# Attention and MLP layers on one core: room for all groups' shifted tokens, and the exponential ahead of the squares of k

**Trace summary.** One profiled execution on the slowest core, in us unless ns is written; L12 is line 12 of the kernel. 1 busy time (PEld: TensorE's weight loads), 2 busy tenths in 40 slices (PEclk: granted clock), 3 DMA queues, 4 the chain that ended last, 5 costly groups with the idle time before them and its releaser, 6 DMA issues.

```text
span 3725.6 us, 119896 instructions
## 1 busy us (share of the span) xinstructions
PE 3341.5 (90%) x45750; PEld 2753.9 (74%) x45750; DVE 3071.8 (82%) x4961; ACT 1972.9 (53%) x3751; POOL 2756.3 (74%) x1891
## 2 busy tenths in 40 slices
PE   4666999997999997999997999997999997999997
PEld 3555788876788876788876788876788876788876
DVE  4887999985999985999984999984999984999985
ACT  2333566653566653566653566653566653566653
POOL 2334888883888883888883888883888883888882
PEclk8887999999999999999998999999999999999998
DMA  1001000001000001000001000001000001000001
GB/s 39 8 7 32 7 4 5 4 6 49 8 4 5 4 6 46 11 4 5 4 6 46 11 4 5 4 6 45 11 4 5 4 6 46 11 4 5 4 7 43
DMA packets 147822, 50.12 MB, mean 13 GB/s; under 512 B 124828, under 2 KB 146208, under 8 KB 146976
## 3 DMA queue, kind: packets, MB, share of 16 engines
q1 hardware_dynamic: 147744, 48.93, 5.2%
HBM read 21.75 MB, written 2.10 MB: 6 GB/s over the span
## 4 chain that ended last, share of the span: by engine, by line
PE 52%; DVE 16%; ACT 14%; issue 8%; SPq 3%; DMA 3%; POOL 2%; DVEq 1%; ACTq 0%; POOLq 0%
PE banks L623 33%; PE banks L757 9%; PE banks L746 6%; DVE t L1087 6%; ACT prob L536 6%; ACT sq L532 5%; DMA fxs<-xf 3%; ACT sq L528 3%; POOL frs L457 1%; PE banks L677 1%; DVE fst L1180 1%; SPq L288 1%; DVE x_l L994 1%; DVE x_p L1192 1%; PE banks L721 1%
## 5 line engine op out<-in xcount | busy, mean ns | idle before, releaser
L419 POOL TENSOR_TENSOR rinv<-rinv,neghalf 128x16 f32<-128x16 f32 x384 | 1124.1, 2927 | 32.1
L429 POOL TENSOR_TENSOR qk<-t,rinv 128x1024 f32<-128x1024 f32 x384 | 732.1, 1906 | 30.1
L528 ACT ACTIVATE sq<-banks 128x512 f32<-128x512 f32 x384 | 230.1, 599 | 982.5 <-PE banks L623 982.5
L623 PE MATMUL banks<-wqkv_hi,xs_hi 128*128 128x512 f32 (+1 forms) x1536 | 595.7, 388 | 47.7 <-DVE t L1087 20.0
L1072 DVE TENSOR_TENSOR t<-banks,tab 128x1024 f32<-128x1024 f32 x384 | 470.1, 1224 | 140.5 <-ACT sq L532 140.3
L623 PE MATMUL banks<-wqkv_hi,xs_lo 128*128 128x512 f32 (+1 forms) x1536 | 524.1, 341 | 0.1
L623 PE MATMUL banks<-wqkv_lo,xs_hi 128*128 128x512 f32 (+1 forms) x1536 | 523.7, 341 | 0.0
L411 POOL TENSOR_TENSOR sq<-sq 128x512 f32<-128x512 f32 x384 | 493.0, 1284 | 25.1 <-ACT sq L532 18.2
L1078 DVE TENSOR_TENSOR banks<-banks,tab 128x1024 f32<-128x1024 f32 x384 | 469.5, 1223 | 0.2
L1087 DVE TENSOR_TENSOR t<-banks,t 128x1024 f32<-128x1024 f32 x384 | 467.4, 1217 | 1.0
L757 PE MATMUL banks<-ident,qk 128*128 128x128 f32 x3072 | 437.8, 280 | 10.6 <-POOL qk L429 10.6
(11 more groups left out here) (122 smaller groups left out, 6273.4 us busy)
## 6 DMA issues: line engine op xcount, KB each, us to landing
wcur<-in_L_ffn_Wqkv_dram SPq DMA_DIRECT2D x6, 1536.0 KB, 6.3
xc<-xf SPq DMA_DIRECT2D x193, 32.0 KB
xc<-xf SPq DMA_DIRECT2D x386, 15.8 KB
fxs<-xf SPq DMA_DIRECT2D x48, 128.0 KB
fxs<-xf SPq DMA_DIRECT2D x96, 63.0 KB
wcur<-in_L_ffn_Wo_dram SPq DMA_DIRECT2D x6, 512.0 KB, 7.4
xr<-in_x_dram SPq DMA_DIRECT2D x4, 512.0 KB, 6.2
ctxs<-in_ctx_dram SPq DMA_DIRECT2D x32, 64.0 KB, 1.7
```

The source lines that it names most:

```text
L419: pool.tensor_tensor(rinv[:, k, :, :], rinv[:, k, :, :], neghalf[:, :].rearrange("p (a b) -> p a b", a=2), ALU.pow).then_inc(S("a_rinv"), 1)
L429: pool.tensor_tensor(qk[:, k, :, :, :], t1[:, k, :, :, :], rinv[:, k, :, :].unsqueeze(3).to_broadcast([P, 2, HH, DH]), ALU.mult).then_inc( ...
L528: act.activation(sq[:, k, 0, :, :], src[:, 0, :].rearrange("p (h d) -> p h d", d=DH), ACT.Square).then_inc(S("a_sq_q"), 1)
L623: return pe.matmul(dst, a, b, start=start, stop=stop, skip_group_check=True)
```

**Timings so far.**

| | before |
|---|---|
| median of 3 runs | 3730.93 us (3730.53 to 3731.66) |
| profiled execution: its time | 3727.74 us |
| profiled execution: its span | 3725.6 us |
| granted TensorE clock, mean | 0.961 |
| TensorE busy (PE) | 3341.5 us, 90% |
| VectorE busy (DVE) | 3071.8 us, 82% |
| ScalarE busy (ACT) | 1972.9 us, 53% |
| GpSimd busy (POOL) | 2756.3 us, 74% |

**Computes.**

```python
def shift_tokens(t):
    a, s = jnp.split(t, 2, -1)
    s = jnp.pad(s, ((0, 0), (1, 0), (0, 0)))[:, :-1]
    return jnp.concatenate([a, s], -1)

def attn_layer(x, Wqkv, qs, ksc, Wo):
    ...
    q = l2norm(q) * qs
    k = l2norm(k) * ksc
    ...
    q = q * cos * scale + rotate_half(q) * sin * scale
    inv = 1.0 / scale
    k = k * cos * inv + rotate_half(k) * sin * inv
    out = local_attention(q, k, v)      # softmax over a window of keys
    out = out.transpose(0, 2, 1, 3).reshape(b, n, INNER)
    return out @ Wo

def ffn_layer(x, g, bln, W1, b1, W2, b2):
    mu = x.mean(-1, keepdims=True)
    var = ((x - mu) ** 2).mean(-1, keepdims=True)
    xn = (x - mu) / jnp.sqrt(var + 1e-05) * g + bln
    hg = xn @ W1 + b1
    a, gate = jnp.split(hg, 2, -1)
    return a * jax.nn.gelu(gate, approximate=False) @ W2 + b2

for i in range(DEPTH):                  # DEPTH = 6
    x = attn_layer(shift_tokens(x), Wqkv[i], q_scale[i], k_scale[i], Wo[i]) + x
    x = ffn_layer(shift_tokens(x), ln_g[i], ln_b[i], W1[i], b1[i], W2[i], b2[i]) + x
```

**Change tried.**

`fxs` gets room for all 32 tiles. Its memory is shared with buffers that only the cross-attention uses (`xpT`, `xv`, `wx`, `wxT`), and so the rows that must be zero are cleared after the cross-attention. The SyncE program issues a group's load during the attention, as soon as the residual of its tiles is written, and the last two groups behind the last tile; `load_scales` moves into the attention too, and `load_attn` behind the group loads. On ScalarE, the step takes the exponential ahead of the squares of k.

```diff
-        wx = sb("wx", [P, 4, DM])
-        wxT = sb("wxT", [P, 4, DM])
+        wide = sb("wide", [P, TILES * DM])
+        fxs = wide[:, :].rearrange("p (t d) -> p t d", d=DM)
+        xpT = wide[:, 0:2 * XG * P].rearrange("p (k j q) -> p k j q", k=2, q=P)
+        xv = wide[:, 2 * XG * P:3 * XG * P].rearrange("p (k b j g d) -> p k b j g d", k=4, b=2, g=2, d=XD)
+        wx = wide[:, 3 * XG * P:3 * XG * P + 4 * DM].rearrange("p (n d) -> p n d", n=4)
+        wxT = wide[:, 3 * XG * P + 4 * DM:3 * XG * P + 8 * DM].rearrange("p (n d) -> p n d", n=4)
...
             def shifted_group(l, g):
 
-                hold(sp, S("f_xn"), l * GROUPS + g)
-                token_shifted(lambda p, d: fxs[p, :, d],
+                hold(sp, fxs_loaded, (l * GROUPS + g) * 16 * PARTS)
+                hold(sp, S("a_res"), l * OUTS + 2 * GT * g + 2 * GT + 1)
+                token_shifted(lambda p, d: fxs[p, bass.ds(GT * g, GT), d],
                               lambda p, d: xf[p, bass.ds(GT * g + 1, GT), d], fxs_loaded)
...
                 load_mlp_weights(l)
-                with sp.Fori(3, TILES) as t:
+                with sp.Fori(3, 2 * GT) as t:
                     shifted_tile(l, t)
-                hold(sp, S("a_res"), l * OUTS + 2 * GT + 1)
-                shifted_group(l, 0)
+                hold(sp, S("tab_crossed"), l + 1)
+                hold(sp, S("tab_direct"), l + 1)
+                load_scales(l if last else l + 1)
+                with sp.Fori(0, GROUPS - 2) as g:
+                    shifted_group(l, g)
+                    for t in range(GT):
+                        shifted_tile(l, GT * g + 2 * GT + t)
+                shifted_group(l, GROUPS - 2)
+                shifted_group(l, GROUPS - 1)
                 if not last:
                     hold(sp, S("a_y"), (l + 1) * OUTS)
                     load_attn(l + 1)
-                hold(sp, S("tab_crossed"), l + 1)
-                hold(sp, S("tab_direct"), l + 1)
-                load_scales(l if last else l + 1)
-                hold(sp, S("a_res"), (l + 1) * OUTS)
-                with sp.Fori(1, GROUPS) as g:
-                    shifted_group(l, g)
...
-            hold(sp, S("shifted_cleared"), 2)
+            hold(sp, S("shifted_cleared"), 3)
...
-            for shifted in (xc[:, :], fxs[:, :, :]):
-                pool.memset(shifted, 0.0).then_inc(S("shifted_cleared"), 1)
+            pool.memset(xc[:, :], 0.0).then_inc(S("shifted_cleared"), 1)
...
             rstd_out(TILES - 1)
+            pool.wait_ge(S("x_out"), TILES)
+            for row in (0, SEQ):
+                pool.memset(fxs[row:row + 1, :, DM // 2:DM], 0.0).then_inc(S("shifted_cleared"), 1)
+            pool.wait_ge(S("shifted_cleared"), 3)
...
                     squares_q(l, s + 4, k % 2)
-                if within(i, k, 4):
-                    squares_k(l, s + 4, k % 2)
                 if k in waiting:
                     waiting[k]()
                 if within(i, k, 1):
                     exps(n + 1)
+                if within(i, k, 4):
+                    squares_k(l, s + 4, k % 2)
                 act.wait_ge(S("a_otr"), n)
```

More of the change, by code:

```diff
@@ L128, in gated_flamingo_kernel @@
         xk = xb("k", [P, 2, P])
-        xv = xb("v", [P, 4, 2, XG, 2, XD])
         xnm = xb("nm", [P, XH])
@@ L133, in gated_flamingo_kernel @@
         xrl = xb("rl", [P, 2, XH])
-        xpT = xb("pT", [P, 2, XG, P])
         xo = xb("o", [P, DM])
@@ L145, in gated_flamingo_kernel @@
         xs_lo = sb("xs_lo", [P, 2, XW], fp32r)
-        fxs = sb("fxs", [P, GT, DM])
         scales = sb("scales", [P, 4, DH])
@@ L1179, in stats_tokens @@
                     for t in range(GT):
-                        m = dve.bn_stats(fst[:, t, :], fxs[:, t, :])
+                        m = dve.bn_stats(fst[:, t, :], tile_of(fxs, GT * g + t))
                     m.then_inc(S("f_st"), 1)
@@ L1191, in norm_tokens @@
                     for t in range(GT):
-                        m = dve.tensor_scalar(fxn[:, t, :], fxs[:, t, :], fmv[:, t, 0:1], frs[:, t:t + 1],
+                        m = dve.tensor_scalar(fxn[:, t, :], tile_of(fxs, GT * g + t), fmv[:, t, 0:1], frs[:, t:t + 1],
                                               ALU.subtract, ALU.mult)
```

**Forecast.** Six layers of 64 attention steps were taken as bound by one ring of VectorE, ScalarE and TensorE, about 7 us a step. Sum: 3731 + 270 - 75 + 4 = 3930 us, between 3870 and 3975 us.

**Outcome.** Run time went up by 4.6%.

The kernel after takes 3902.07 us (median of 4 runs, 3897.72 to 3905.65), against 3730.73 us before: a ratio of 1.0458 [1.044, 1.0477], 171 us slower. The profiled execution has a span of 3899.7 us, 174 us more than before.

What follows compares the result with a forecast made beforehand.

Steps and rivals of the forecast that it cites:

- The shift of the rotary product: In each attention step, VectorE's rotary product starts 0.93 us later, waiting for the squares of k; the exponential only 0.08 us earlier.
- The slack ahead of the residual: In the attention step, VectorE's 0.20 us wait for TensorE absorbs delay; a step grows about 0.75 us, about 270 us over 360.
- The start of the MLP: Between attention and MLP, group 1 statistics start about 11 us earlier a layer because the tokens are already there.
- The ring over groups: In the MLP, TensorE is busy 48.62 of 51.00 us, so at most 2.4 us more a layer is gained.
- The delay at the start: Before layer 0, clearing the first row of each sequence adds about 4 us, an estimate.
- The strongest way to the other side: Other waits in the attention step absorb VectorE's longer wait, leaving only the MLP gain: about 3655 us; faster by over 0.2%: 0.06.

**Why the prediction was right, and which of its terms were mis-sized.**

**What set the time.** The main cause is the order on ScalarE. VectorE subtracts the row maximum from the scores and then, in its fixed order, begins a rotary product that waits for the squares of k. With the exponential ahead, the squares of k cannot start before the subtraction has ended and the exponential is issued. VectorE stood idle 1.25 us a step instead of 0.34 us, 487.9 us in all instead of 140.5. The order alone, put into the kernel before, made it 3986.5 us from 3730.9, so it costs 256 us; the room for all groups alone made it 3642.7 us, so it gains 88 us; both together are the measured 171 us within 4 us.

That VectorE takes no other work into this wait by itself was tested: with the sum of squares moved ahead of the rotary product, into the wait, the changed kernel fell from 3902.1 to 3790.6 us. The Trainium skill, page "PSUM — Partial Sum Buffer", section "Engine vs sequencer instructions", says that "ScalarE/VectorE/GpSimdE queues are strict FIFO". The trace agrees: before the move, the sum of squares, whose input GpSimd had finished at 658.99, started at 666.75, only after the wait of 1.25 us and the product.

**The shift of the rotary product: right.** The forecast was 0.93 us later, with the exponential only 0.08 us earlier. Measured from the start of the subtraction, in one step, it is 0.91 us later and the exponential 0.10 us earlier. Over the 360 steps that have both operations, the rotary product starts 1.96 us behind the subtraction with the order alone, against 1.01 us before: 0.95 us later on average.

**The slack ahead of the residual: too small.** The forecast let a step absorb 0.20 us, the idle time that VectorE showed ahead of the residual. That leaves 0.73 us, which it rounded up to 0.75 us a step, 270 us in all. In the step read before, the residual started 1.42 us after the second product (664.52 to 665.94); in the step read after, where it waits for nothing, 1.13 us (667.34 to 668.47). So the slack there was 0.29 us: an operation of 1.22 us lets the next start about 0.09 us before its own record ends, and the idle column does not count that. The second product before:

```profile
664.52 1.22 DVE L1078 TENSOR_TENSOR banks<-banks,tab 128x1024 f32<-128x1024 f32 x1
```

Over the 360 steps this distance fell from 1.40 to 1.13 us on average, so a step absorbed 0.27 us, not 0.20, and grew by 0.68 us (7.17 to 7.85 us), 245 us in all. With the order alone the kernel lost 256 us; the rest lies outside these steps.

**The start of the MLP: right.** About 11 us a layer were expected, since the tokens of group 1 would already be there. In layer 0 the statistics of group 1 began 11.65 us after the last residual before (844.85 to 856.50) and 0.21 us after it now (893.65 to 893.86): 11.4 us gained. Before:

```profile
856.50 0.87 DVE L1180 BATCH_NORM_STATS2 fst<-fxs 128x6 f32<-128x128 f32 x4 [11.36 <-DMA fxs<-xf]
```

**The ring over groups: too small, and not TensorE's.** At most 2.4 us a layer were allowed, since TensorE showed 48.62 us busy of 51.00 us over six groups, and 12.5 us were taken for start and ring together. Layer 0 gained 14.9 us from its last attention residual to the next layer's first rotary product (82.4 us before, 67.5 us after). A turn of the ring, one group of four tiles, fell from 8.40 to 7.50 us, the mean of five turns.

The step that failed is the reading of TensorE's busy share as the limit of the ring. In one turn of the kernel before, the chain that ended last holds no work of TensorE. The next load could be issued only when the group before it had been normalised, and issue, load, statistics and normalising came round in 8.44 us (869.30 to 877.74; start us, length us, what; SPq is SyncE issuing the load):

```profile
869.30 0.68 SPq L286
870.13 0.83 SPq L288
871.09 2.31 DMA fxs<-xf
873.42 0.88 DVE fst L1180 x4
...
876.93 0.61 DVE x_p L1192 x2
877.74 0.68 SPq L286
```

With the tokens of all groups there, the chain of a turn is TensorE's transposes (L873) and products (L629), 7.54 us (907.54 to 915.08):

```profile
907.54 0.44 PE banks L873 x4
907.97 7.11 PE banks L629 x42
915.08 0.44 PE banks L873 x4
```

The busy time hid this in part. The next two lines are two turns of each kernel, with 94 matmuls recorded in both (stretch and length; busy time and count of PE, PEld, DVE, ACT, POOL; granted clock; DMA share and GB/s). Before:

```profile
891.70:908.60 16.90, 15.58 (x94) 12.38 (x93) 9.96 (x34) 7.00 (x11) 5.06 (x6) 1.00 0.14 34
```

After:

```profile
925.92:941.01 15.09, 15.09 (x94) 12.33 (x92) 10.24 (x33) 6.78 (x10) 5.01 (x7) 1.00 0.00 0
```

The granted clock is 1.00 in both, so the clock is not what changed. A matmul's record of 0.39 us, with the next one starting 0.23 us later, covers part of a wait that follows it. In one turn before, the transposes started 0.78 us after the last product of the hidden layer (885.26 to 886.04), where 0.23 us is usual, and the idle column shows 0.40 us:

```profile
885.26 0.39 PE L623 MATMUL banks<-fx_lo,w_hi 128*85 128x512 f32 x1
886.04 0.66 PE L867 MATMUL banks<-ident,x_p 128*128 128x128 f32 x4 [0.40 <-DVE x_p L1192]
```

The Trainium skill, page "Trainium Kernel Development and Optimization", section "Performance Expectations", calls matmul busy time "a bad metric for how close a kernel is to roofline, because matmuls are pipelined". This case agrees: two turns that were 92% busy had 11% to give (16.90 to 15.09 us).

**The delay at the start: too small, though the clearing was right.** About 4 us were estimated, without a row for it. The two clearings take 3.65 us, and GpSimd splits layer 0's weights only behind them:

```profile
360.88 3.65 POOL L400 MEMSET wide<- 1x2048 f32 x2 [0.44 <-DVE xf L1045]
```

The first rotary product starts 7.1 us later (368.07 to 375.21), 6.0 us later with the room alone, 5.2 us later in the changed kernel with the sum of squares moved, and not later with the order alone (368.09). The last tile of the cross-attention comes later as well: by 4.1 us in the kernel after, by 2.9 and 2.2 us in those two, and not with the order alone. So it goes with the room too; why is open.

**The sum.** 3930 us was forecast and 3902 us measured, inside the range. The errors of the two large terms point the same way: the order costs 256 us, not 270, and the room gains 88 us, not 71 (75 less 4). The strongest way to the other side, that other waits would absorb VectorE's longer wait, did not happen: the residual gave back 0.27 us of the 0.95 us in a step, and the rest stayed. The room without the order took 3642.7 us, near the 3655 us of that case.

**What to carry to other kernels.**

When an engine's program is reordered, look first at which engine waits for the operation that is moved back, and what it could do meanwhile: here the exponential gained 0.10 us a step and the engine that then bounds the step lost 0.91 us. Read the limit of a ring from its chain and not from a busy share: the loads set the turn of 8.44 us while TensorE showed 48.62 us busy of 51.00 us. Take apart a change that has two parts: the room for all groups was worth 88 us, hidden behind the order's 256 us. A wait can be made cheaper by moving work into it by hand, but only until the next chain binds: 0.6 us of work moved into the wait returned 0.31 us.

**What was not expected of the hardware.**

- Idle columns understate waits on both engines. On VectorE, an operation that waits for nothing starts about 0.09 us before the record of the one before it ends (1.13 us behind a 1.22 us product); on TensorE the record of a 512-column product is 0.39 us long and the next starts 0.23 us after it.
- VectorE's second product, which waits for the rotary product right before it, started 1.26 us behind it, against 1.14 us for an operation that did not wait for it: about 0.12 us. What that time is made of was not told apart.
- Clearing one row of 2048 elements takes GpSimd about 1.8 us (3.65 us for two), while 512 elements in each of 128 partitions took 0.54 us in the kernel before: its time went with the elements of a partition, and the 127 idle partitions saved nothing.
